# Part of the expert gating and of the first tile's slabs placed in the wave layer's block, first output units made in attention

**Profile.** How to read it: one execution, slowest core, us unless ns; L and a number is a source line. 1 busy time by engine, 2 the same in 40 slices (tenths; PEclk the granted TensorE clock), 3 DMA queues, 4 the chain that set the end, 5 groups by cost and what they waited for, 6 DMA issues and landing times. The chain is left out here.

```text
span 755.8 us, 10762 instructions; the slowest of 8 cores (728.2 to 755.8 us)
## 1 busy us (share of the span) xinstructions
PE 646.0 (85%) x3768; PEld 466.7 (62%) x3768; DVE 572.2 (76%) x1080; ACT 426.6 (56%) x720; POOL 357.7 (47%) x236
## 2 busy tenths in 40 slices
PE   3969886999999979999998767956977959999986
PEld 1657574888888856668896353322422458887875
DVE  0697676776777768874674985997998669999995
ACT  1764324123322226643332568896988769999970
POOL 2430356013000000007661637775867849999991
PEclk9999996999999989999999876988986979999999
DMA  5516403000000000000001100000000032121121
GB/s 116 182 28 197 167 1 89 1 1 1 0 1 1 0 1 1 1 1 1 1 1 43 56 1 1 0 1 0 1 1 1 3 87 53 55 60 55 54 74 42
DMA packets 20899, 26.14 MB, mean 35 GB/s; under 512 B 5364, under 2 KB 16214, under 8 KB 20582
## 3 DMA queue, kind: packets, MB, share of 16 engines
q1 hardware_dynamic: 20838, 25.38, 11.5%
HBM read 23.71 MB, written 1.66 MB: 34 GB/s over the span
## 5 line engine op out<-in xcount | busy, mean ns | idle before, releaser
L2911 DVE TENSOR_TENSOR_SCAN h<-da,state,PS 128x384 f32<-128x384 f32 x128 | 116.4, 993 | 3.3 <-PE PS L2748 2.3
L1087 DVE SCALAR_TENSOR_TENSOR acc<-PS,rw,acc 128x192 f32<-128x192 f32 x192 | 71.2, 413 | 35.1 <-PE PS L1004 17.7
L912 POOL TENSOR_TENSOR wmoh_lo<-mix,wmoh_hi 128x1024 fp32r<-128x1024 f32 x16 | 38.6, 2419 | 100.3 <-ACTq L1203 84.3
L2888 POOL TENSOR_TENSOR hc<-h,c_sb 128x768 f32<-128x768 f32 x43 | 78.4, 1846 | 11.1 <-DVE h L2911 10.6
L2748 PE MATMUL PS<-ident,tok 128*128 128x128 f32 x384 | 61.1, 285 | 9.7 <-DVE h L2911 6.3
L1004 PE MATMUL PS<-wmoh_hi,xhi 128*128 128x512 f32 x192 | 63.1, 411 | 5.4 <-POOL xlo L964 5.4
L2284 POOL TENSOR_TENSOR dt<-dt,u 128x1024 f32<-128x1024 f32 x22 | 53.5, 2434 | 25.1 <-ACT dt L2500 22.2
L964 POOL TENSOR_TENSOR xlo<-xT,xhi 128x256 fp32r<-128x256 f32 x16 | 11.7, 733 | 110.4 <-ACT xhi L1111 110.4
L2832 ACT ACTIVATE tok<-dtu,b_cols 128x512 f32<-128x512 f32 x96 | 62.3, 721 | 2.0 <-DVE dtu L2896 2.0
L1004 PE MATMUL PS<-wmoh_hi,xlo 128*128 128x512 f32 x192 | 61.6, 403 | 0.0
L1004 PE MATMUL PS<-wmoh_lo,xhi 128*128 128x512 f32 x192 | 61.5, 402 | 0.0
(11 more groups left out here) (313 smaller groups left out, 1730.2 us busy)
## 6 DMA issues: line engine op xcount, KB each, us to landing
c_sb<-bc_rows SPq DMA_DIRECT2D x32, 192.0 KB, 3.1
toep<-kernel_rows SPq DMA_DIRECT2D x1, 4096.0 KB, 18.0
scratch<-in_Wmoh SPq DMA_DIRECT2D x2, 1536.0 KB, 7.9
xT<-in_xT SPq DMA_DIRECT2D x4, 512.0 KB, 7.3
tok<-in_x SPq DMA_DIRECT2D x1, 2048.0 KB, 12.5
wo_in<-in_Wo SPq DMA_DIRECT2D x1, 1024.0 KB, 6.0
w_x_in<-in_W_in SPq DMA_DIRECT2D x2, 512.0 KB, 5.4
dt<-in_W_dt SPq DMA_DIRECT2D x1, 1024.0 KB, 5.0
```

The lines of the kernel that those rows point to most:

```text
L912: pool.tensor_tensor(mix_lo[u % 4][:, :, 0:width], mix[:, u % 2, :, 0:width], mix_hi[u % 4][:, :, 0:width].bitcast(F32), ALU.subtract).the ...
L1087: op = dve.scalar_tensor_tensor(acc[:, i % 2, e % 4, :], expert(e), rw[:, i, e:e + 1], acc[:, i % 2, e % 4, :], ALU.mult, ALU.add)
L2888: pool.tensor_tensor(hc_at[p % 3][:, :, 0:width], h[:, s_ % 2, 2 * j:2 * j + 2, 0:width], c_sb[:, s_ % 3, 0:width].unsqueeze(1).broadcast_ ...
L2911: dve.tensor_tensor_scan(h[:, s_ % 2, m, 0:width], da[:, s_ % 2, m, 0:width], fill_bank(("b", s_, m))[:, 0:width], first, ALU.mult, ALU.ad ...
```

**Timings so far.**

| | before |
|---|---|
| time, median of 3 runs | 755.12 us (753.95 to 797.54) |
| profiled execution, its own time | 757.58 us |
| span of the slowest core (core 1) in it | 755.8 us |
| spans of the odd cores (16 tiles) | 755.8, 746.4, 750.4, 749.7 us |
| spans of the even cores (10 tiles) | 728.2, 733.7, 729.1, 730.4 us |
| granted TensorE clock, mean, cores | 0.925 to 0.933 |
| busy TensorE, VectorE, ScalarE, GpSimd | 646.0, 572.2, 426.6, 357.7 us |

**Reference program.**

```python
x = layernorm(x + wave_attention(x))            # L0_attn: "wave branch"
# L0_ffn: mixture of 16 attention experts, head dim 64
logits = normalize(x) @ normalize(sim_matrix) - sigmoid(gates)
mask   = logits > 0, or the best 2 experts where none is positive
rw     = softmax(relu(logits) where mask)       # [tokens, 16]
q = sum_e rw[:, e] * (x @ q_proj[e])            # the same for k and v
attn  = softmax(causal(q @ k.T / 8)) @ v
mixed = attn[:, None, :] * rw[:, :, None]
y = sum_e mixed[:, e] @ o_proj[e]
x = layernorm(x + y)
# then layer 1: a selective scan and a mixture of MLPs, not touched
```

**Modification.**

- The gating functions, `rw`, the work tiles and the high and low parts of x move to a helper that both blocks use. The gating is cut at tile 4 instead of tile 8, and its first part, the logits of group 0, the high and low parts of x for tiles 0 and 1, and slabs 0 to 4 of tile 0 stand in the first block.
- In that block VectorE's share of the experts' low parts moves ahead, and GpSimd's norms move back.
- The attention block clears and fills `pick` (which now shares memory with the parts of x), joins the first sides earlier, widens the weights of unit 0 within its last row, and makes the high and low parts of unit 1 as well as of unit 0.

```diff
@@ def expert_weights(...): new, holds what head_mixture had
+    gated = [slice(0, groups[0].stop), slice(groups[1].start, part.tiles)]
+    work = tile(L, "gate_work", [P, 4 * TILES * EXPERTS])
+    x_parts = tile(L, "x_parts", [P, 2, 2, KC, P], F32R)
+        def slab(pe, i, j):
+            for q, (x, half, k) in enumerate(passes):
+                last = pe.matmul(bank(j), x[:, i % 2, k, :], wmoh[half][:, k, j * CHUNK:(j + 1) * CHUNK],
+                                 start=(q == 0), stop=(q == len(passes) - 1))
+            last.then_inc(pr, 1)
...
@@ wave_branch, gpsimd
-                if g >= 2:
-                    norm(g - 2)
+                if g == 1:
+                    norm(0)
+                    E.rest_of_x(pool, 0)
+                    E.rest_of_x(pool, 1)
             for piece in range(G, 2 * KC - 1):
                 C.experts_low(pool, piece)
-            norm(G - 2)
-            norm(G - 1)
+            for g in range(1, G):
+                norm(g)
@@ wave_branch, tensor
-                if i in (min(10, tiles - 1), 14):
+                if i in (min(TURN_FIRST, tiles - 2), min(14, tiles - 1)):
                     ln1.transpose(pe, turned)
                     turned += 1
             pe.wait_ge(*C.similarity_ready)
-            for g in range(turned):
-                logits(g)
+            logits(0)
+            pe.wait_ge(sem("x_lo_ready"), 1)
+            pe.wait_ge(sem("experts_low_ready"), 2 * KC)
+            pe.wait_ge(su, tiles)
+            for j in range(EXPERTS * QKV // CHUNK - 1):
+                E.slab(pe, 0, j)
             for g in range(turned, G):
                 ln1.transpose(pe, g)
-                if g == 2 and turned == 1:
-                    logits(1)
@@ wave_branch, scalar
                 ln1.copy(act, g)
+                if g == 0:
+                    act.wait_ge(*ln1.copied_through(0))
+                    E.round_x(act, 0)
+                    E.round_x(act, 1)
+                if g == 1:
+                    E.exp_logits(act, 0)
@@ wave_branch, vector
                 ln1.statistics(dve, g)
+                if g == G - 2:
+                    C.experts_low(dve, 2 * KC - 1)
                 if g:
                     ln1.scale(dve, g - 1)
+            E.gating(dve, 0)
             ln1.scale(dve, G - 1)
-            C.experts_low(dve, 2 * KC - 1)
@@ head_mixture
-    pick = tile(s, "pick", [P, EXPERTS * EHD // P, P], F32R)
+    pick = E.x_parts[:, :, :, :, :].rearrange("p h w k n -> p (h w k) n")
-    mix = tile(s, "mix", [P, 2, 4, 2 * P])
+    mix = [E.work[:, :].rearrange("p (k n) -> p k n", k=4), tile(s, "mix", [P, 4, 2 * P])[:, :, :]]
@@ the block of the slabs: gpsimd, tensor, vector, scalar
-                pool.memset(pick[:, :, :].bitcast(F32), 0.0).then_inc(pz, 1)
-                pool.memset(sides[:, 0:P], 0.0)
-                pool.memset(rw2[:, :, :], 0.0)
-                pool.tensor_tensor(same[:, :]..., ALU.add)
                 for i in range(tiles):
+                    (sides, rw2 and same made at i = 2, 3 and 4)
-                    for j in range(SLABS):
+                    for j in range(0 if i else SLABS - 1, SLABS):
...
                     if i == 0:
-                        for g in range(2, G):
+                        for g in range(1, G):
                             logits(g)
-                gating(0)
                 for i in range(tiles):
                     if i == 1:
-                        gating(1)
+                        E.gating(dve, 1)
-                round_x(0)
-                round_x(1)
-                exp_logits(0)
-                    if i in (6, 7):
-                        (fill of two rows of pick)
@@ attention: gpsimd, tensor, vector, scalar
-        by_act = [c in ACT_COPIES for _, c, _ in chunks]
+        by_act = [c in ACT_COPIES or (i == tiles - 1 and c == 2) for i, c, _ in chunks]
+                pool.memset(pick[:, :, :].bitcast(F32), 0.0).then_inc(pz, 1)
                 rest(pool, 0)
+                rest(pool, 1)
                         turn(first[i] + c)
+                        if i == 9 and c == 0:
+                            pe.wait_ge(wl, 1)
+                            join_sides(pe, 0, 3)
+                        if i == tiles - 1 and c == 1:
+                            pe.wait_ge(mr, tiles)
+                            pe.wait_ge(picked, 2)
+                            widen_weights(pe, 0)
-                    if i == min(10, tiles - 1):
-                        pe.wait_ge(wl, 1)
-                        join_sides(pe, 0, 3)
-                pe.wait_ge(mr, tiles)
-                widen_weights(pe, 0)
+                pe.wait_ge(ac, 1)
+                widen_weights(pe, 1)
                 values(len(pairs) - 1, 0)
                 values(len(pairs) - 1, 1)
-                pe.wait_ge(ac, 1)
-                widen_weights(pe, 1)
+                            if i == tiles - 1 and chunks[n][1] == 1:
+                                weigh_values(dve, 0)
                 normalize(G - 1)
-                weigh_values(dve, 0)
+                weigh_values(dve, 1)
                 keep_values(len(pairs) - 1)
-                weigh_values(dve, 1)
+                    if i in (2, 3):
+                        (fill of two rows of pick)
-                    if i == min(11, tiles - 1):
-                        keep_joined(act, 0, 3)
+                            if i == 9 and chunks[n][1] == 0:
+                                keep_joined(act, 0, 3)
                 round_high(act, 0)
+                round_high(act, 1)
@@ output block: gpsimd and scalar
-                for u in range(1, U):
+                for u in range(2, U):
```

More of the change, by code:

```diff
@@ L221, in build_program, with expert_weights, round_x, rest_of_x @@
             layers(SECOND)
+def expert_weights(part, L, tile, sem, bank, xT, wmoh, simn, gate_sig, ss, rs):
+    groups = quads(part.tiles)
+    G = len(groups)
+    gated = [slice(0, groups[0].stop), slice(groups[1].start, part.tiles)]
+    rw = tile(L, "rw", [P, TILES, EXPERTS])
+    work = tile(L, "gate_work", [P, 4 * TILES * EXPERTS])
+    lg, ex, rep = (work[:, x * TILES * EXPERTS:(x + 1) * TILES * EXPERTS].rearrange("p (i e) -> p i e", e=EXPERTS)
+                   for x in range(3))
+    fb = rep
+    top8 = work[:, 3 * TILES * EXPERTS:3 * TILES * EXPERTS + TILES * 8].rearrange("p (i e) -> p i e", e=8)
+    best = work[:, 3 * TILES * EXPERTS + TILES * 8:3 * TILES * EXPERTS + TILES * 9]
+    x_parts = tile(L, "x_parts", [P, 2, 2, KC, P], F32R)
+    xhi, xlo = x_parts[:, 0, :, :, :], x_parts[:, 1, :, :, :]
+    sp_, lr, lt, le, lx = (sem(n) for n in ("norm_root", "logits_mm", "logits_taken", "logits", "logits_exp"))
+    gd, hi, lo, pr = (sem(n) for n in ("weights_done", "x_hi_ready", "x_lo_ready", "slab_ready"))
+    SLABS = EXPERTS * QKV // CHUNK
+    passes = [(x, half, k) for x, half in ((xhi, 0), (xhi, 1), (xlo, 0)) for k in range(KC)]
+    class Steps:
+        @staticmethod
+        def slab(pe, i, j):
[3 more added lines that the diff above has]
+            last.then_inc(pr, 1)
+        @staticmethod
+        def round_x(act, i):
+            if i >= 2:
+                act.wait_ge(pr, SLABS * (i - 1))
+            act.activation(xhi[:, i % 2, :, :], xT[:, :, i * P:(i + 1) * P], ACT.Copy).then_inc(hi, 1)
+        @staticmethod
+        def rest_of_x(pool, i):
+            pool.wait_ge(hi, i + 1)
+            if i >= 2:
+                pool.wait_ge(pr, SLABS * (i - 1))
+            pool.tensor_tensor(xlo[:, i % 2, :, :], xT[:, :, i * P:(i + 1) * P],
+                               xhi[:, i % 2, :, :].bitcast(F32), ALU.subtract).then_inc(lo, 1)
+        @staticmethod
+        def exp_logits(act, half):
+            w = gated[half]
+            act.wait_ge(le, half + 1)
+            act.activation(ex[:, w, :], lg[:, w, :], ACT.Exp).then_inc(lx, 1)
+        @staticmethod
+        def gating(dve, half):
+            w = gated[half]
+            n = w.stop - w.start
+            def wide(a):
+                return a.unsqueeze(2).broadcast_to([P, n, EXPERTS])
+            dve.wait_ge(sp_, G if half else 1)
+            dve.tensor_scalar(rs[:, w], rs[:, w], 1e-12, None, ALU.max)
+            dve.drain()
+            dve.reciprocal(rs[:, w], rs[:, w])
+            dve.drain()
+            dve.wait_ge(lr, G if half else 1)
+            dve.tensor_tensor(lg[:, w, :], bank(5 + 2 * half)[:, 0:n * EXPERTS].rearrange("p (i e) -> p i e", e=EXPERTS),
+                              wide(rs[:, w]), ALU.mult).then_inc(lt, 1)
+            dve.drain()
+            dve.tensor_tensor(lg[:, w, :], lg[:, w, :],
+                              gate_sig[:, :].unsqueeze(1).broadcast_to([P, n, EXPERTS]), ALU.subtract)\
+               .then_inc(le, 1)
+            dve.drain()
+            for i in range(w.start, w.stop):
+                dve.max(top8[:, i, :], lg[:, i, :])
+            dve.drain()
+            dve.tensor_copy(best[:, w], top8[:, w, 0])
+            dve.drain()
+            dve.memset(top8[:, w, 2:8], -3e38)
```

(87 more changed lines are left out.)

18 lines of the change are left out of this document (5 added, 13 removed).

**Effect.** Change in run time: +1.3%.

| | before | after |
|---|---|---|
| time, median | 755.93 us (4 runs, 753.95 to 797.54) | 765.87 us (4 runs, 759.69 to 769.5) |
| ratio of the undisturbed runs | | 1.0129, 95% interval 1.0096 to 1.0162 |
| profiled execution, its own time | 757.58 us | 767.35 us |
| spans of the odd cores (16 tiles) | 755.8, 746.4, 750.4, 749.7 us | 758.7, 765.5, 763.9, 759.4 us |
| spans of the even cores (10 tiles) | 728.2 to 733.7 us | 734.2 to 740.4 us |

The kernel became slower by 1.3%, about 10 us. One of the four runs of before (797.54 us) was disturbed, and such runs are left out of all ratios and of the times of the experiments. The slowest core is still one of 16 tiles, so the question is where those four cores lost time.

What follows compares the result with a forecast made beforehand. Where the change acts, TensorE was taken to bound the kernel. The terms -4.1 + 1 + 0.5 + 0.1 gave -2.5 us, so 752.6 us, range 748.0 to 756.5.

Steps and rivals of the forecast that it cites:

- the sum: Whole kernel: -4.1 for the front, +1 second gating, +0.5 attention's rows, +0.1 end of attention, together -2.5 us.
- The bound: Stage of the expert slabs: TensorE is busy all the time, 533 matmuls in 120 us, 8.1 us per tile.
- the 6.8 us that were counted: First block: five of tile 0's six slabs, 30 matmuls, take 6.8 us there at the steady rate.
- The first block should end about 7 us later.: First block: early slabs run beside the gating of four tiles, about 6 us, moving its end back about 7 us.
- The new block then starts with one slab, 2.2 us, and 8 more logit matmuls, 0.9 us.: Start of the slabs' block: one slab, low clock at first, and extra logits at 3.64/32 us each.
- The 1 us for the gating: Slabs' block: the second gating, now covering 12 tiles, may stop TensorE once for about 1 us.
- About 1 us at worst half hidden: +0.5: Inside attention: two rows of pick cost ScalarE about 1 us at worst, half hidden, so +0.5 us.
- The first unit was there already, and TensorE has other work after the barrier: +0.1: End of attention: second unit's 2.4 us GpSimd subtraction moves ahead of the barrier; between -0.5 and +0.7, counted +0.1 us.
- The strongest rival: First block: early slabs at half clock take 13 us, not 6.8, ending at 758.5 us; no chance of its own given.

**Why the prediction was wrong.**

The prediction was 752.6 us, a gain of 2.5; the kernel took 765.87, a loss of about 10 us. The direction failed. The main cause is not one term but two halves of like size, shown by running each alone: with the changed first block and slabs alone the kernel is 0.52% slower, with the changed attention and output blocks alone 0.48%, and both together 1.29%. In front, a late GpSimd subtraction and a low clock under the logit matmuls ate more than the early slabs won; at the back, two jobs inside the attention's rows and a subtraction that now ends last ahead of a barrier had almost no price in the sum.

**The bound was right.** TensorE bounds the slabs: from the first slab of tile 3 to the last slab it takes 111.3 us before and 111.6 after, and the idle 4 us at the start of the slabs' block did go. The five slabs in the first block took the 6.8 us that were counted on three of four cores. The slowest core is one of 16 tiles, as the prediction had it.

**"The first block should end about 7 us later."** In the mean of the four 16-tile cores it ended 10.7 us later. The term left out the order of GpSimd's list. The norm and the two low parts of x were put ahead of its third piece of the experts' low parts, so this 3.4 us subtraction fell on VectorE's variance of the third group. That operation, 0.17 us long, waited for it and took 1.8 to 3.4 us, and scaling, transposing and the slabs came later by that. With the piece put back ahead, the operation is 0.17 us on all cores and the block ends 7.5 us later than before. So 7 was a fair size for the rest, though its reason was not exact: the gating of four tiles took 4.6 us and not 6. The Trainium skill's "SBUF — State Buffer", section "Who interferes with whom", says that a `tensor_scalar` of VectorE in a 2-port mode and a GpSimd operation take one pair of ports as an exclusive lock and the later one blocks for the whole instruction; the trace agrees as far as it goes, since the operation's end (108.33 us) is the subtraction's end (108.30) within 0.03 us; the mode of the operation it does not show.

**"The new block then starts with one slab, 2.2 us, and 8 more logit matmuls, 0.9 us."** The sum gave 11.1 us won behind the barrier, less 1 for the second gating; 6.1 were. The 1 us for the gating had its size: from tile 1's first slab to tile 2's it takes 10.4 us in the mean, before 9.4. The miss is the logits. The sum let them take 3.64 + 0.9 = 4.6 us; they took 7.2 us on two cores and 10.3 on the other two, before 3.64 on all. A part is the count: the rate of 3.64 us for 32 was one of the trace's records, of which each logit matmul has two, so that four more tiles are 16 more (48 against 32), 1.8 us and not 0.9. More is the clock: the 48 take 5.4 us at full clock. Before, they came after 10 us of slabs, with the clock back at full. Now one slab precedes them, behind 2.3 to 2.5 us without work at the barrier, and the granted clock is 0.50 in all of them on two cores; on the other two it is back at 1.00 for 3.4 us and falls to 0.50 again in the middle of the logits, with TensorE busy without a gap. Putting the logits and the second gating behind tile 1 cut the way from the block's start to tile 3 from 30.1 to 28.0 us; they then ran at full clock on three of four cores, but the clock fell behind them and the slabs there took 10.2 us in place of 8.6.

**"About 1 us at worst half hidden: +0.5" for the attention's rows.** It was 2.5. The fill of pick is in a chain of short early rows, and what the rows show behind it is 1.2 us, with nothing hidden. The move of the join and of the turned weights' parts to the start of row 9 had no term at all: ScalarE waits 1.87 us there for the turned weights. With that move alone undone the last row starts 1.3 us earlier.

**"The first unit was there already, and TensorE has other work after the barrier: +0.1" for making the high and low parts of output unit 1 ahead of the barrier too.** This step failed clearest. The work after the barrier cannot begin before the barrier, and unit 1's 2.4 us subtraction became the last thing ahead of it. TensorE's idle time there rose from 2.3 to 3.35 us on all four cores, and the matmuls behind ran wholly or partly at half clock, 3.7 to 4.4 us; before they took 2.3 on three cores and 3.7 on the fourth. With unit 1's rounding and subtraction put back behind the barrier, and nothing else, the first projection came 4.1 us earlier and the kernel took 759.59 us, 0.52% over before in place of 1.29%. The rest of the early output work was worth having: from the last value matmul to the first projection that kernel needed 3.6 us, before 6.0.

**The strongest rival** was that the early slabs run at half clock and hold the first block back by 13 us, ending at 758.5 us. It is partly what happened: on one of four profiled cores the five early slabs took 9.5 us instead of 6.8, and that core ended slowest. It had only the front, not the back. The range of 748.0 to 756.5 missed the result because four terms were too small or missing, about 4 us each for the first block and the logits and about 2 each for the attention's rows and the handover, and no other was too large by as much. A part of it is luck: the slowest of four cores sets the time, each with its own phases of the clock. At the first slab of tile 3 the front had cost 2.3 and 2.8 us on the cores where the low clock lasted 17 us, and 6.6 on those where it lasted 24 and 27.

What stays open: the fill of pick was not run by itself; why the clock fell where it did was not tested; and of the time from the first projection to the end, 1.5 us more than before, nothing was. The kernel with the back alone has 410.8 us there and that with the front alone 407.7, against 407.9 before and 409.4 in the full change, but the changed kernel with only GpSimd's third piece moved, whose code there is the same, has 407.0. So no cause is claimed for it.

**What to carry to other kernels.**

Work moved ahead of a barrier is free only while it is not what ends last there: name, for each engine, what it does last ahead of the barrier, add the chain (here weigh, round, subtract: 1.2 + 1.1 + 2.4 us), and compare that with the time at which the other engines are done. When an item is put earlier in one engine's list, look at what everything behind it in that list will now run beside, above all long GpSimd operations beside short VectorE ones. And price the first work behind an idle gap at both clocks: behind a gap of 3.3 to 3.5 us at the end of attention the same matmuls took 2.3 us at full clock on all cores of one kernel and 3.1 to 4.4 on those of the others. Put work there with nobody waiting on it, not the one thing that the next engine needs.

**What the runs showed of the hardware.**

A VectorE `tensor_scalar` of 128x4 that begins 0.03 us after a GpSimd subtraction lasts until that ends, 3.42 us in place of 0.17. The same is seen on all four cores (1.8 to 3.4 us), and in the kernel before at the second group (0.8 to 1.2 us), each time with an end within 0.03 us of the subtraction's.

The clock fell in a stretch without any gap. In the kernel with the logits behind tile 1, TensorE was busy without a gap through 48 matmul records of 16 columns at full clock (5.42 us), and the granted clock fell to 0.5 as they ended, so that the slabs behind them ran at 1.2 GHz for 3.4 us; the 8 us of slabs ahead of them had run at 2.4 GHz. In the full change it fell inside the same logits on two cores. The Trainium skill's "TensorE: Matmul & The Clock Gate", section "What's actually happening", says that the clock follows how busy the engine has been recently; the low clock behind the idle gap of 2.3 to 2.5 us at the barrier agrees with it; these stretches show a fall with no idle time ahead of it.

The same change of program gave one core 17 us of low clock around the first barrier and another 27, in one execution, for the same instructions, and with it 4 us of difference at tile 3.
